# An attention-convolution kernel on one core: GpSimd's loop body rotated, ScalarE's band loads split around an eviction, x1's store issued from ScalarE

### Which function is being tuned?

```python
x = x + _L0_conv_ref(_gn(x), w_qkv, w_v, w_proj)      # layer 0
x = x + _L1_conv_ref(_gn(x), gamma, beta, W)          # layer 1
# x is (4, 128, 128, 128), f32, NHWC; _gn normalises groups of 4 channels

def _csa(x, w_qkv, w_v, w_proj):                      # layer 0, K2 = 9, HEADS = 4
    att = einsum('bhwc,oc->bhwo', x, w_qkv)           # 324 logits a pixel
    att = softmax(att.reshape(B, N, HEADS, K2, K2).transpose(0, 2, 1, 3, 4) * scale)
    patches = ...                                     # the 3x3 neighbours of each pixel
    v = einsum('pij,bnpj->bnpi', w_v, patches)        # one 128x128 product for each neighbour
    out = einsum('bhnpq,bhnqd->bhnpd', att, v)        # 9 outputs a pixel and head
    ...                                               # each added at its place in the 3x3 window
    return einsum('bhwc,oc->bhwo', y, w_proj)

def _L1_conv_ref(x, gamma, beta, W):                  # layer 1
    out_bn = gamma * (x - mean) * rsqrt(var + EPS) + beta
    x_bin = sign(out_bn)
    return conv3x3(x_bin padded with 1, sign(W) * mean|W|)
```

### What was edited?

On GpSimd, the body of a step is cut at another place: the work on xn, on a_s low and on the squares of x1 now stands at the end of step s with pair indices larger by one, and no longer at the start of step s+1. On ScalarE, of the six band loads of an odd step four stand between the first and the second eviction of values and two behind Exp, where all six stood behind the second eviction and ahead of Exp. The store of x1 is issued at the end of ScalarE's step, and no longer at the end of SyncE's.

```diff
--- before.py
+++ after.py
@@ -604,14 +604,8 @@
                                 load_values(i, u)
                             if u % 2 == 1 and valid(i, u, -2):
                                 load_bands(i, u)
-                            if valid(i, u, -6):
-                                slot, it = place(i, u, -6)
-                                sp.wait_ge(x1_done, s - 5)
-                                sp.dma_start(x1_d[bass.ds(2 * s - 12, 2)].rearrange("r w c -> w r c"), x1_s[:, slot]).then_inc(s_st[slot], 16)
 
                         run_steps(sp, step)
-                        for k in range(4):
-                            sp.wait_ge(s_st[k], 16 * IT)
 
                     @block.tensor
                     def _(pe):
@@ -724,12 +718,12 @@
 
                     @block.scalar
                     def _(act):
-                        def load_bands(i, u):
+                        def load_bands(i, u, cut):
                             slot, it = place(i, u, -2)
                             half = slot // 2
                             act.wait_ge(s_wa[half], 16 * (it + 1))
                             av = a_d[half].rearrange("(j t) (q c) -> j q t c", j=JT, q=K2)
-                            for j in range(1, JT, 2):
+                            for j in range(1, JT, 2)[cut]:
                                 act.dma_start(band[K2 * j:K2 * (j + 1), half, :, j:j + 3, :].rearrange("q t m c -> q t (m c)"),
                                              av[j]).then_inc(s_ra[half], 16)
 
@@ -747,14 +741,16 @@
                             s = 4 * i + u
                             if valid(i, u, 0):
                                 values_hi(i, u, 0)
-                                values_hi(i, u, 1)
                             if u % 2 == 1 and valid(i, u, -2):
                                 after(act, y_done, least(i, s - 4))
-                                load_bands(i, u)
+                                load_bands(i, u, slice(0, 4))
                             if valid(i, u, 0):
+                                values_hi(i, u, 1)
                                 act.wait_ge(d_done, 2 * s + 2)
                                 ep = e[:, u % 2].rearrange("p r x q -> p (r x q)")
                                 act.activation(ep, ep, ACT.Exp, scale=exp_scale[:, 0:1]).then_inc(e_done, 1)
+                            if u % 2 == 1 and valid(i, u, -2):
+                                load_bands(i, u, slice(4, 6))
                             if valid(i, u, 2):
                                 slot, it = place(i, u, 2)
                                 act.wait_ge(s_xl[slot], 16 * (it + 1))
@@ -779,7 +775,14 @@
                                 act.activation(carry[:, u % 2].rearrange("p a (r w) -> p a r w", r=2),
                                                ps_y[:].rearrange("p a (w r) -> p a r w", w=W)[:, :, 2:4, :], ACT.Copy).then_inc(carry_done, 1)
 
+                            if valid(i, u, -6):
+                                slot, it = place(i, u, -6)
+                                act.wait_ge(x1_done, s - 5)
+                                act.dma_start(x1_d[bass.ds(2 * s - 12, 2)].rearrange("r w c -> w r c"), x1_s[:, slot]).then_inc(s_st[slot], 16)
+
                         run_steps(act, step)
+                        for k in range(4):
+                            act.wait_ge(s_st[k], 16 * IT)
 
                     @block.vector
                     def _(dve):
@@ -864,35 +867,10 @@
                     def _(pool):
                         def step(i, u):
                             s = 4 * i + u
-                            if valid(i, u, 1):
-                                slot, it = place(i, u, 1)
-                                rows = xn[:, :, 2 * slot:2 * slot + 2]
-                                xv = xf[:]
-                                pool.wait_ge(xf_done, s + 2)
-                                after(pool, v_done, 3 * s - 5)
-                            if valid(i, u, -1):
-                                pool.wait_ge(ahi_done, s)
-                                pool.tensor_tensor(a_rows((u - 1) % 4, 1), an[:].rearrange("p r q (j c) -> p r (q j) c", c=DH),
-                                                   a_rows((u - 1) % 4, 0), ALU.subtract).then_inc(alo_done, 1)
-                            if valid(i, u, 1):
-                                pool.tensor_copy(rows[:, 0, :, TILES:TILES + W], xv).then_inc(xhi_done, 1)
-                                pool.wait_ge(xhi_done, s + 2)
-                                pool.tensor_tensor(rows[:, 1, :, TILES:TILES + W], xv, rows[:, 0, :, TILES:TILES + W],
-                                                   ALU.subtract).then_inc(xlo_done, 1)
-                                pool.wait_ge(xlo_done, s + 2)
                             if valid(i, u, -7):
                                 slot, it = place(i, u, -7)
                                 img = it // IPI
-                                pool.wait_ge(x1_done, s - 6)
-                                after(pool, stat_done, s - 7)
-                                x1p = x1_s[:, slot].rearrange("p r c -> p (r c)")
-                                sum_p, sq_p = (t[:, bass.ds(img, 1), :].rearrange("p a c -> p (a c)") for t in (acc_sum, acc_sq))
-                                pool.tensor_tensor(x1_sq[:], x1p, x1p, ALU.mult).then_inc(sq_done, 1)
-                            if valid(i, u, 1):
-                                pool.tensor_copy(rows[:, :, :, 0:TILES - 1], rows[:, :, :, W + 1:W + TILES]).then_inc(ends_done, 1)
-                                pool.tensor_copy(rows[:, :, :, W + TILES + 1:XW], rows[:, :, :, TILES:2 * TILES - 1]).then_inc(ends_done, 1)
-                            if valid(i, u, -7):
-                                pool.tensor_tensor(sum_p, sum_p, x1p, ALU.add).then_inc(sq_done, 1)
+                                sq_p = acc_sq[:, bass.ds(img, 1), :].rearrange("p a c -> p (a c)")
                                 pool.wait_ge(sq_done, 2 * (s - 6))
                             if valid(i, u, 0):
                                 pool.wait_ge(r_done, s + 1)
@@ -902,6 +880,35 @@
                                                    ALU.mult).then_inc(an_done, 1)
                             if valid(i, u, -7):
                                 pool.tensor_tensor(sq_p, sq_p, x1_sq[:], ALU.add).then_inc(stat_done, 1)
+                            if valid(i, u, 2):
+                                slot, it = place(i, u, 2)
+                                rows = xn[:, :, 2 * slot:2 * slot + 2]
+                                xv = xf[:]
+                                pool.wait_ge(xf_done, s + 3)
+                                after(pool, v_done, 3 * s - 2)
+                            if valid(i, u, 0):
+                                pool.wait_ge(ahi_done, s + 1)
+                                pool.tensor_tensor(a_rows(u, 1), an[:].rearrange("p r q (j c) -> p r (q j) c", c=DH),
+                                                   a_rows(u, 0), ALU.subtract).then_inc(alo_done, 1)
+                            if valid(i, u, 2):
+                                pool.tensor_copy(rows[:, 0, :, TILES:TILES + W], xv).then_inc(xhi_done, 1)
+                                pool.wait_ge(xhi_done, s + 3)
+                                pool.tensor_tensor(rows[:, 1, :, TILES:TILES + W], xv, rows[:, 0, :, TILES:TILES + W],
+                                                   ALU.subtract).then_inc(xlo_done, 1)
+                                pool.wait_ge(xlo_done, s + 3)
+                            if valid(i, u, -6):
+                                slot, it = place(i, u, -6)
+                                img = it // IPI
+                                pool.wait_ge(x1_done, s - 5)
+                                after(pool, stat_done, s - 6)
+                                x1p = x1_s[:, slot].rearrange("p r c -> p (r c)")
+                                sum_p = acc_sum[:, bass.ds(img, 1), :].rearrange("p a c -> p (a c)")
+                                pool.tensor_tensor(x1_sq[:], x1p, x1p, ALU.mult).then_inc(sq_done, 1)
+                            if valid(i, u, 2):
+                                pool.tensor_copy(rows[:, :, :, 0:TILES - 1], rows[:, :, :, W + 1:W + TILES]).then_inc(ends_done, 1)
+                                pool.tensor_copy(rows[:, :, :, W + TILES + 1:XW], rows[:, :, :, TILES:2 * TILES - 1]).then_inc(ends_done, 1)
+                            if valid(i, u, -6):
+                                pool.tensor_tensor(sum_p, sum_p, x1p, ALU.add).then_inc(sq_done, 1)
 
                         run_steps(pool, step)
 
```

### Where does the old version spend its time?

The page is one execution under the profiler, slowest core; times in us unless marked ns, Lnnn a source line. Parts: engine busy times, 40 slices in busy tenths (PEclk is TensorE's granted clock), DMA queues, the critical chain, the costliest instruction groups (busy, mean ns, idle before and its releaser), DMA issues. The chain is left out here.

```text
span 3159.0 us, 158994 instructions
## 1 busy us (share of the span) xinstructions
PE 2753.9 (87%) x64859; PEld 2476.2 (78%) x64859; DVE 2358.8 (75%) x3770; ACT 1457.1 (46%) x2220; POOL 1915.8 (61%) x2452
## 2 busy tenths in 40 slices
PE   7878999988999898998998989898989989678887
PEld 3368888887888888888888888887888888667777
DVE  9966777776777776777776777776777777399998
ACT  3445555554555554555554555554555555211211
POOL 2046666666666666666666666666666666345555
PEclk9989999999999999999999999999999999799999
DMA  6557777777777777777777777777777777466665
GB/s 233 211 150 212 217 219 223 219 214 209 217 217 217 217 217 207 216 216 218 212 215 205 218 216 219 218 217 209 212 213 218 215 213 220 119 166 174 176 177 158
DMA packets 629672, 650.84 MB, mean 206 GB/s; under 512 B 46560, under 2 KB 461220, under 8 KB 625064
## 3 DMA queue, kind: packets, MB, share of 16 engines
q1 hardware_dynamic: 553128, 602.74, 64.7%
q10 hardware_dynamic: 76032, 39.84, 5.2%
HBM read 188.34 MB, written 152.06 MB: 108 GB/s over the span
## 5 line engine op out<-in xcount | busy, mean ns | idle before, releaser
L641 PE MATMUL ps_v<-wv_h,xn 128*128 128x128 f16 x9216 | 915.4, 221 | 102.1 <-POOL xn L893 76.7
L675 PE MATMUL ps_y<-band,vt 117*64 117x45 f16 (+1 forms) x40960 | 869.5, 204 | 54.1 <-issue 50.5
L900 POOL TENSOR_TENSOR an<-e,ri 128x648 f32<-128x648 f32 x256 | 481.4, 1880 | 713.8 <-issue 556.9
L675 PEld LDWEIGHTS ps_y<-band,vt 117*64 117x64 f16 x40960 | 805.9, 117 | 120.5 <-issue 63.1
L743 ACT ACTIVATE v_s<-ps_v 128x768 f16<-128x768 f32 x768 | 618.7, 806 | 564.5 <-PE ps_v L641 563.2
L641 PEld LDWEIGHTS ps_v<-wv_h,xn 128*128 128x128 f16 x9216 | 741.1, 99 | 147.8 <-POOL xn L893 81.0
L641 PE MATMUL ps_v<-wv_l,xn 128*128 128x128 f16 x4608 | 822.6, 220 | 10.5 <-issue 10.5
L820 DVE TENSOR_TENSOR v_s<-ps_v,v_s 128x768 f16<-128x768 f32 x768 | 717.8, 949 | 99.6 <-ACT v_s L743 99.1
L793 DVE TENSOR_REDUCE mx<-ps_l 128x36 f32<-128x324 f32 x512 | 251.4, 491 | 314.2 <-PE ps_l L651 314.2
L641 PEld LDWEIGHTS ps_v<-wv_l,xn 128*128 128x128 f16 x4608 | 454.5, 99 | 31.5 <-issue 10.0
L875 POOL TENSOR_TENSOR a_s<-an,a_s 128x648 f16<-128x648 f32 x256 | 376.0, 1469 | 74.0 <-ACT a_s L775 72.6
(11 more groups left out here) (179 smaller groups left out, 3287.5 us busy)
## 6 DMA issues: line engine op xcount, KB each, us to landing
vt<-v_s SPq DMA_DIRECT2D x1024, 234.0 KB
a_scratch<-a_s SPq DMA_DIRECT2D x128, 648.0 KB, 5.8
vt<-v_s SPq DMA_DIRECT2D x256, 216.0 KB
band<-a_scratch SPq DMA_DIRECT2D x896, 50.6 KB
band<-a_scratch ACTq DMA_DIRECT2D x768, 50.6 KB
xc<-in_x SPq DMA_DIRECT2D x32, 1024.0 KB, 4.8
x_in<-in_x SPq DMA_DIRECT2D x256, 128.0 KB, 4.2
x_scratch<-x_s SPq DMA_DIRECT2D x256, 128.0 KB, 4.4
```

The source lines that it names most:

```text
L641: last = pe.matmul(ps_v[k][:, o:o + C], xn[:, a, row, TILES * dj:TILES * dj + W], wv[b][:, q * C:(q + 1) * C], start=n == 0, stop=n == 2)
L675: last = pe.matmul(o[:, col:col + hi - lo, r:r + 3], vt[0:KT, slot // 2, t, row, 64 * h:64 * h + 64], win[:, h, l, lo:hi, :], start=tile = ...
L900: pool.tensor_tensor(an[:], e[:, u % 2].rearrange("p r x q -> p r q x"), ri[:, u % 2].unsqueeze(2).to_broadcast([P, 2, K2, NPH]), ALU.mult ...
```

### How fast was the old version?

| | |
|---|---|
| time, median of 3 | 3141.99 us (3138.78 to 3145.38) |
| time of the profiled execution | 3160.86 us |
| span in its trace | 3159.0 us |
| TensorE matmul busy | 2753.9 us (87%) |
| VectorE busy | 2358.8 us (75%) |
| GpSimd busy | 1915.8 us (61%) |
| ScalarE busy | 1457.1 us (46%) |
| HBM traffic | 108 GB/s over the span |

### Did it help?

New time over old: 1.0123, so slower.

The changed kernel took 3182.62 us, median of 4 (3168.14 to 3192.29), against 3143.18 us before (3138.78 to 3145.38). The ratio is 1.0123, with a 95% interval of 1.0075 to 1.0172: slower by 1.2%, beyond the interval though a small difference. A second set of runs on another chip gave 1.011 (1.0077 to 1.0144).

A forecast was written before the change was run, and what follows sets the result against it. TensorE was taken to set the pace in layer 0's row loop, idling for xn and y_s: 3142 - 84 (61 + 23 of those waits) + 25 for new waits = 3083 us, predicted as 3085 us, range 3035 to 3138 us.

The forecast's parts named there:

- The GpSimd part: GpSimd's row loop: only the loop boundary moves, with the same order and waits; should be worth nothing.
- an early Exp removes them: ScalarE's odd steps: Exp near 1310.4 instead of 1311.88, softmax sum 1.1 us sooner, exceeding TensorE's 0.81 us wait.
- 80%: TensorE's waits for xn, 76.7 us over the whole run: share expected to go, 61 us.
- 35%: TensorE's waits for VectorE's fold y_s, 65.4 us over the whole run: share expected to go, 23 us.
- 57 us for this and the store together: Whole kernel: 84 us of waits gained, 25 us given back, 3142 to 3083 us, stated as 3085 us.
- Four loads cost 4 x 0.365 = 1.5 us: ScalarE's odd steps: four band loads, 1.5 us together, fall into its wait between its two evictions.
- The store adds about 0.5 us of issue: End of ScalarE's step: x1's store adds about 0.5 us of issue, eating part of the 1.1 us gain.
- 25 us to all new waits together: Whole run: 25 us given back to new waits from the 84 us gain.
- The way in which it would end slower: Row loop: ps_v evictions 0.3 us late in 256 steps, TensorE waiting, nothing gained: 3142 + 77 = 3219 us; slower 0.09.

The follow-up runs named there:

- the rotation alone: The kernel before with only GpSimd's loop body cut at the new place (xn of pair s+2 at the end of step s): 3156.57 us, ratio 0.9982.

### Why was the prediction wrong?

The main cause of the slowdown is that x1's store was put on ScalarE's queue just ahead of the four band loads that ScalarE has to issue before its second eviction. With the stores still on ScalarE but issued in pairs at the end of odd steps, where no load follows them, the kernel ran at 0.9845 of the kernel before; with the store as the change has it, on the same chip, at 1.011. Between these two the first load went from 0.88 to 0.31 us, the stretch from the first load's start to the fourth's end from 3.69 to 2.93 us, and TensorE's wait for x1's add from 120.2 to 45.1 us in a window of 2200 us of the row loop. The path is: four loads end late, ScalarE's second eviction of values starts late (3.81 us behind the first, against 3.10 us with the stores in pairs and 2.33 us before the change), VectorE's low part and the x1 add behind it start late, and TensorE's transposes, which write the other half of the PSUM tile that the add reads, wait for it. The 0.76 us in each of 128 odd steps make 97 us at most; the two kernels are 90 us apart.

The price has two parts. A step of the loop took 10.11 us with the store ahead of the loads and 9.75 us with the stores in pairs. Of the 0.36 us, 0.27 us is more idle time of TensorE (1.05 against 0.78 us), and 0.09 us is TensorE being busy longer for the same work (9.06 against 8.97 us). The second part goes with the granted clock, which stood at 1.2 GHz, the lower of its two levels, for 92.2 us of the 2200 us against 34.1 us. In the profiled execution of the changed kernel 12 of 18 such stretches began within 2 us of the end of a wait for x1's add of 1.8 to 2.5 us. Between the traces of the changed kernel and of the kernel before, the idle time of a step grew by only 0.03 us, as the new wait replaced the old ones, and the busy time by 0.05 us; the clock was at the lower level for 71.7 us against 41.0 us. That the clock costs these shares is read from the traces; no run changed it alone.

Point by point:

- *The GpSimd part is worth nothing in the loop.* Right. The engine's order of instructions is the same but for the place of the branch, and the rotation alone ran at 0.9982 (0.9955 to 1.0009).
- *The waits for xn and y_s come from Exp standing behind six load issues, and an early Exp removes them.* Right. In the changed kernel TensorE's wait for xn fell from 64.2 to 15.6 us, three quarters, where the prediction took 80%, and that for y_s from 50.7 us to nothing in the same window, where it took 35%. With all six loads behind Exp, and the store still on ScalarE, these two waits were 4.6 and 4.7 us, and the kernel ran at 0.9893. With the split loads and the store put back on SyncE it ran at 0.9863, 43 us less than before by its ratio, where the prediction had 57 us for this and the store together.
- *Four loads cost 4 x 0.365 = 1.5 us and fit into the wait between the two evictions.* Wrong. 0.365 us is the mean of one group of six behind the second eviction, at a time when SyncE issued its own band loads; over all steps the first four took 1.79 us there. Moved ahead of the eviction, next to SyncE's vt loads, four took 2.93 us even without the store, twice the estimate, and TensorE had 41.0 us of a new wait for x1's add. Exp came 0.7 us sooner than before and not 1.5 us, by the mean distance from ScalarE's first eviction. The prediction let the softmax sum start when x1's add ends and left that add where it was; it started 4.05 us after ScalarE's first eviction before the change, 4.82 us with the loads alone moved and 5.52 us with the store ahead of them.
- *The store adds about 0.5 us of issue and only eats a part of the gain.* This is the step that turned the sign. The issue itself is as short as estimated, 0.42 us, but its cost was taken as its own length. The load issued next took 0.84 instead of 0.27 us, and the four together 0.76 us more than without it, at the very place where ScalarE had no slack left. The store's price there was 2.6% of the time (1.0123 against 0.9863), about 80 us, where the prediction gave back 25 us to all new waits together.
- *The way in which it would end slower: evictions 0.3 us late in each step, TensorE waiting for its two ps_v buffers, nothing gained.* The delayed evictions were the right suspect, the rest was not: TensorE waited 0.3 us in all for a ps_v buffer and 121.6 us for x1's add, which stands behind the low parts in VectorE's order and holds ps_m. And it was not slower with nothing gained: 99 us of the old waits went, and more was lost.

The Trainium skill, page DMA: Bandwidth & Descriptors, section Issuing engines are not separate DMA queues, says that DMAs of different engines share the same 16 DMA engines, and that starting them from several engines only saves sequencer time, "which is usually small relative to the DMA itself". The trace agrees for one store: its issue took 0.42 us, against 3.6 us from issue to landing. The time at stake here is the sequencer's, and four load issues in a row were not small against ScalarE's work: they held it for 3.69 us in each odd step.

The store is not special among issues. Sorted by what stood around them, loads that started within 0.4 us of the end of another load's issue, while SyncE was issuing a vt load, took 0.90 us in the mean, both with the store on SyncE (229 issues) and with the stores in pairs (240). Loads that started as closely behind the store in the changed kernel took 0.93 us (78 issues). Loads more than 2 us behind any issue of ScalarE took 0.27 us (98 issues, store on SyncE) and 0.31 us (105 issues, stores in pairs), with a vt load in progress on SyncE too. The store adds an issue of its own and takes the short first place away from the first load.

What stays open: that SyncE's vt loads are what makes closely following issues long is this sorting of the traces, not an experiment, as no run moved the vt loads. In the kernel before, where no load follows closely, moving the store to ScalarE cost 0.9% (1.006 to 1.0117); 17 of these 26 us at most go through Exp, which came 0.13 us later in each odd step, and the rest has no cause shown. That pairs of stores at the end of odd steps cost nothing of the kind (0.9845 against 0.9863 with the store on SyncE, on two chips; their intervals overlap) says that the place matters there too, but not by what path.

### What carries over to other kernels?

Price a DMA issue at the place where it will stand, not by its mean elsewhere: ask what the same queue issued just before and what the other queue is issuing at that time, and compare the sum with the slack of the compute instruction behind it. When an engine issues loads ahead of work that others wait for, keep stores of that engine away from them, for instance two together in the step that has no loads. And follow an eviction's delay through the next engine's order: the wait that grew here was for an add that has nothing to do with the eviction except its place in VectorE's queue. Last, when one wait is traded for another, compare the granted clock too and not only the sum of the waits.

### What did the runs show of the hardware?

- The issue of a DMA load on ScalarE took 0.27 us in the mean with no store ahead of it, 0.84 us when the issue of a 128 KB store from the same engine had ended 0.23 us before (median), and 0.31 us when it had ended 2.6 us or more before.
- ScalarE's second to fourth band loads took 0.43 to 0.54 us each where SyncE was mostly issuing its load of x or its band loads, and 0.83 to 0.91 us where it was mostly issuing vt loads, with the store on SyncE in both. SyncE's vt loads did not lengthen in the mean: 1.03 us in both.
- With TensorE's granted clock at its lower level (0.50 of full in the profile's row) one of the 128x128 matmuls of `values` took 314 ns in the mean, and 219 ns four microseconds later at full clock. Most of the stretches at the lower level in the changed kernel, 12 of 18, began within 2 us of the end of a wait of 1.8 to 2.5 us for x1's add.
